# Selective scan with gated output and ternary layer: other places for the gate's sigmoid and product, two activations, and one exponential

**Profiler page.** One profiled execution on the slowest core, in us unless ns is written; L12 is line 12 of the kernel. 1 busy time (PEld: TensorE's weight loads), 2 busy tenths in 40 slices (PEclk: granted clock), 3 DMA queues, 4 the chain that ended last, 5 costly groups with the idle time before them and its releaser, 6 DMA issues. The chain is left out here.

```text
span 119.4 us, 1625 instructions; the slowest of 8 cores (118.1 to 119.4 us)
## 1 busy us (share of the span) xinstructions
PE 103.6 (87%) x456; PEld 76.5 (64%) x456; DVE 101.8 (85%) x268; ACT 84.9 (71%) x199; POOL 91.1 (76%) x60
## 2 busy tenths in 40 slices
PE   6999959968987799998694799976999999999980
PEld 6974126845767598586482685854678788679620
DVE  2068789999989999999991969999999998999481
ACT  4036777799999989999299955993999897201110
POOL 0009797799988999999999999497999995763300
PEclk9999999999999999999999679999999999999999
DMA  3986181189985740000000000000000000000004
GB/s 66 253 231 235 16 287 50 29 207 152 178 312 238 243 128 33 0 0 0 0 0 0 3 0 0 0 3 0 3 5 0 0 0 0 3 0 0 0 0 176
DMA packets 3531, 8.51 MB, mean 71 GB/s; under 512 B 273, under 2 KB 817, under 8 KB 3522
## 3 DMA queue, kind: packets, MB, share of 16 engines
q1 hardware_dynamic: 3522, 8.41, 25.2%
HBM read 7.85 MB, written 0.56 MB: 70 GB/s over the span
## 5 line engine op out<-in xcount | busy, mean ns | idle before, releaser
L343 POOL TENSOR_TENSOR drive<-du,b_rows 128x1024 f32<-128x1024 f32 x16 | 37.6, 2357 | 1.5 <-DVE du L834 1.1
L665 PE MATMUL early_drive<-diag_b,duT 128*128 128x256 f32 x128 | 34.0, 392 | 4.4 <-DVE early_decay L852 3.9
L497 ACT ACTIVATE decay<-own_delta,a_pos 128x256 f32<-128x256 f32 x64 | 29.5, 464 | 5.1 <-DVE weighted L873 3.0
L688 PE MATMUL y_sum<-weighted,front 128*128 128x256 f32 x128 | 32.8, 389 | 0.0
L357 POOL TENSOR_TENSOR weighted<-weighted,c_rows 128x1024 f32<-128x1024 f32 (+1 forms) x13 | 28.5, 2193 | 4.9 <-DVE weighted L873 4.8
L481 ACT ACTIVATE early_decay<-reach,a_pos 128x256 f32<-128x256 f32 x64 | 31.5, 497 | 0.0
L665 PEld LDWEIGHTS early_drive<-diag_b,duT 128*128 128x128 f32 x128 | 23.8, 195 | 10.8 <-DVE early_decay L852 5.9
L873 DVE TENSOR_TENSOR_SCAN weighted<-decay,drive 128x512 f32<-128x512 f32 x24 | 29.3, 1221 | 0.0
L688 PEld LDWEIGHTS y_sum<-weighted,front 128*128 128x128 f32 x128 | 24.6, 195 | 5.6 <-issue 2.5
L852 DVE SCALAR_TENSOR_TENSOR early_decay<-early_decay,early_drive 128x256 f32<-128x256 f32 x64 | 25.8, 417 | 1.7 <-PE early_drive L665 1.1
L802 DVE SCALAR_TENSOR_TENSOR conv<-decay,front,conv 128x511 f32<-128x511 f32 (+5 forms) x9 | 5.8, 658 | 5.4 <-ACT conv L433 5.2
(11 more groups left out here) (110 smaller groups left out, 147.1 us busy)
## 6 DMA issues: line engine op xcount, KB each, us to landing
c_rows<-bc_scratch SPq DMA_DIRECT2D x4, 512.0 KB, 15.6
b_rows<-bc_scratch SPq DMA_DIRECT2D x3, 512.0 KB, 11.8
w_ff<-in_w_ffn SPq DMA_DIRECT2D x1, 1024.0 KB, 7.9
gate<-in_rows SPq DMA_DIRECT2D x1, 1024.0 KB, 6.7
x1T<-in_xT SPq DMA_DIRECT2D x1, 512.0 KB, 19.2
out<-x1b SPq DMA_DIRECT2D x2, 256.0 KB, 2.0
front<-in_front SPq DMA_DIRECT2D x1, 450.5 KB, 7.0
front<-in_front SPq DMA_DIRECT2D x1, 397.0 KB, 4.0
```

Of the source, the lines that this page charges most:

```text
L343: pool.tensor_tensor(drive[:, group % DRIVE_RING], du[:, et % 2, BEFORE:].unsqueeze(1).broadcast_to([P, GN, OWN]), b_rows[:, g * GN:(g + 1 ...
L497: last = act.activation(decay[:, pair % DECAY_RING, half:half + OWN], own_delta[:, et % 2, :], ACT.Exp, scale=a_pos[:, et, n:n + 1])
L665: last = pe.matmul(early_drive[:, pair % 2, c * PN * P:(c + 1) * PN * P], duT[:, et % 2, c, :], diag_b[:, g, c, j:j + PN, :].rearrange("p ...
L688: last = pe.matmul(y_sum[:, 0:OWN], ident, weighted[:, group % WEIGHTED_RING, pair % PG * PN + i, :], start=False, stop=(p == NP - 1 and i ...
```

**Timings so far.**

| | us |
|---|---|
| median of 3 runs (lowest, highest) | 121.33 (120.84, 121.46) |
| the profiled execution | 121.2 |
| span of its slowest core, core 2 | 119.4 |
| spans of all cores | 118.1 to 119.4 |

**Task.**

```
x = x + ssm(context, layernorm(x))
x = x + einsum('bsi,oi->bso', layernorm(x), ternary(weight)) + bias

ssm(h, z):                             # 512 channels (DI), 16 states (DS)
  u = silu(causal_conv4(in_proj(h)) + conv_b)
  dt, B, C = x_proj(u)
  delta = softplus(dt_proj(dt) + b);  A = -exp(A_log)
  state[t] = exp(delta[t] * A) * state[t-1] + delta[t] * u[t] * B[t]
  y = sum_n state[t, n] * C[t, n] + D * u
  return y * silu(z)                   # z = layernorm(x): the gate
ternary(w): threshold 0.7 * mean|w| of each row, values -1, 0, 1
```

**Modification.** Four tables or places are edited; no instruction is added or taken away. The first half's sigmoid stages stand behind steps 18, 19, 21 and 24 instead of 19, 21, 25 and 27. Its product on POOL stands ahead of drive 8 instead of drive 9, so ahead of weighted 5 too. In the front, ScalarE does `silu_u(1)` and `tap(3)` before `absolute(0)`, which waits for w_ff. `a_pos` is made right behind `x_dbl` instead of between the two pieces of the first softplus.

```diff
-POOL_GATE_AT = (9, 12)
+POOL_GATE_AT = (8, 12)
...
-SIGMOID_AT = {19: (0, 0), 21: (0, 1), 25: (0, 2), 27: (0, 3), 34: (1, 0), 36: (1, 1), 38: (1, 2), 40: (1, 3)}
+SIGMOID_AT = {18: (0, 0), 19: (0, 1), 21: (0, 2), 24: (0, 3), 34: (1, 0), 36: (1, 1), 38: (1, 2), 40: (1, 3)}
...
             silu_u(0)
             tap(2)
-            absolute(0)
             silu_u(1)
             tap(3)
+            absolute(0)
             absolute(1)
...
             act.activation(x_dbl[0:2 * DS + DR, :], proj[0:2 * DS + DR, :], ACT.Copy).then_inc(s_x_dbl, 1)
+            act.activation(a_pos[:], a_log, ACT.Exp).then_inc(s_a_exp, 1)
             act.wait_ge(s_b_turned, 1)
...
                 logarithm(0, piece)
-                if piece == 0:
-                    act.activation(a_pos[:], a_log, ACT.Exp).then_inc(s_a_exp, 1)
```

**Estimate beforehand.** POOL's queue order, delaying VectorE's y, was taken as the bound. Core 2: 119.4 - 2.81 - 0.93 + 0.1 = 115.8; core 4, last: 118.5 - 2.32 + 0.1 = 116.3, plus 1.8 is 118.1; median 118.2, range 117.4 to 119.0.

**Outcome.** Faster: a run takes 2.6% less time than it did.

The median is 118.12 us (117.82 to 118.41, 4 runs), against 121.39 (120.84 to 121.56, 4 runs) of the kernel before beside it: a ratio of 0.9744, 95% interval 0.9719 to 0.9768. By this ratio it is 3.1 us less; the two medians lie 3.3 apart. The profiled execution took 117.91. Medians and ratios leave out two executions, 129.58 of the kernel before and 130.79 with the sigmoid alone, in which two cores of one die had a mean clock of 0.81 to 0.83. In lines that stand behind the a_log edit, the kernel after is one line shorter: `sum_early` is L851, `take_y` L898, `threshold` L933.

A forecast was written before the change was run, and what follows sets the result against it.

The forecast's parts named there:

- What bounds the kernel: VectorE carries the main loop; its large wait, 2.67 before y (L899) on core 2, comes from POOL's queue order, not work.
- Gate product at group 8: POOL's product ahead of drive 8 lets L899 start at 63.09, not 65.90: 2.81 gained on core 2, 2.32 on core 4.
- TensorE's clock: Without TensorE's 2.50 stand the clock stays up and step 34's wait goes: 0.93 more on core 2, nothing at clock 1.000.
- Sigmoid: ScalarE's stages at steps 18, 19, 21, 24: cost 0 to 0.3, taken as 0; margin 0.07 at step 23.
- What is late next: VectorE closes up on ScalarE at step 39, 72.11 against about 72.1: cost 0 to 0.3, 0.1 taken with the sigmoid's.
- Silu 1 and tap 3: In the front, ahead of Abs 0: loop start 0 to 0.6 earlier, taken as 0, as the chain hangs on POOL and w_ff.
- Sum: Core 4 ends last: 118.5 - 2.32 + 0.1 = 116.3; with 1.8 outside the span 118.1, and 118.2 for the median.
- (a): Rival, 117.3 to 117.8: cores less apart and the latest gains core 2's 3.6, or the front's gain comes through; chance 0.18.
- (b): Rival: ScalarE becomes what VectorE waits for at steps 23, 24 and 39, giving 118.7; chance 0.15.
- (c): Rival: TensorE's clock still falls on the last core through shorter standings before early_drive, 0.93 more, 119.1; chance 0.06.
- (d): Rival: the wait at L899 only changes its releaser and little is gained, 120 to 121; chance 0.03.
- (e): Rival: sigma after 64.55 holds POOL's queue ahead of drive 8; 2 us later gives 123.3; chance 0.02.

The follow-up runs named there:

- the sigmoid alone: Kernel before with only the first half's sigmoid stages moved to steps 18, 19, 21 and 24, the product still at group 9: 120.78, ratio 0.9989.
- the experiment with idle products: Kernel before with nine unused products of ones by ones on TensorE while it waits for y of tile 0: 120.87 over nine runs, ratio 1.0006.
- the product alone: Kernel before with only the first half's gate product moved to group 8, the sigmoid at its old steps: 118.62, 118.84, 120.11 and 120.24, ratio 0.9876.
- the kernel that took the waits ahead of it: Kernel after with ScalarE's rstd seed behind step 9 instead of 6 and without the three warming TensorE products of pair 8: 117.78 (6 runs).
- the front alone: Kernel before with only silu 1 and tap 3 ahead of Abs 0, a_log as before: 120.54 (12 runs) beside 121.0, ratio 0.9972.

**Why the prediction was right, and where not.**

**What bounds the kernel: right.** The wait before y was a queue order. Moved one place down it grew by a drive, moved up it went.

**Gate product at group 8: right.** The product starts at 59.54 on core 2 (59.91 forecast from the drive that stood there) and y follows step 30 without a wait. On the cores with a clock of 1.000 the rest of the span shrank by 2.1 to 2.3; 2.32 less the 0.1 was forecast. The cover is as computed: weighted 5 ends at 65.51 and is wanted at 68.89, 3.4 for 3.6.

**TensorE's clock: right.** Core 2's rest shrank by 3.7 (2.81 + 0.93 - 0.1 = 3.64), and the experiment with idle products separates the two. Four of the eight cores had it, though, not one; I took the size from core 2 and found it absent on cores 4 and 5.

**Sigmoid: right in its margin, too small in its worth.** The 0.07 at step 23 is 0.07 after. I priced the move as a cost of nothing and never asked what the product would do without it. My expectation for the product alone (118.1 to 118.5) failed by that: the last Exp no longer behind own_delta is 0.5 on VectorE's path once the large wait is gone. The prediction had the number, "from there is 0.52 earlier", and used it for step 39, so its sum held.

**What is late next: right.** Step 39 touches: 0.16 against the 0.1 taken.

**Silu 1 and tap 3: wrong in the step that reads** "a later start costs nothing, and an earlier one will buy nothing: this chain hangs on POOL and on w_ff". The forecast sign of it, "the threshold still ending 5.75 after half_sign starts", fails on seven cores of eight. VectorE, kernel after, core 1 and core 3: last pair of additions of the convolution, threshold, first step.

```profile
15.90 1.52 DVE L801 SCALAR_TENSOR_TENSOR conv<-early_drive,front,conv 128x510 f32<-128x510 f32 x2
17.91 0.17 DVE L933 TENSOR_SCALAR threshold<-abs_sum 128x4 f32<-128x4 f32 x1 [0.48 <-ACT abs_w L512]
...
23.33 0.43 DVE L808 SCALAR_TENSOR_TENSOR proj<-proj,ln_e 128x257 f32<-128x257 f32 x1
...
27.52 0.41 DVE L851 SCALAR_TENSOR_TENSOR early_decay<-early_decay,early_drive 128x256 f32<-128x256 f32 x1
```

```profile
16.05 1.52 DVE L801 SCALAR_TENSOR_TENSOR conv<-early_drive,front,conv 128x510 f32<-128x510 f32 x2
18.06 0.42 DVE L933 TENSOR_SCALAR threshold<-abs_sum 128x4 f32<-128x4 f32 x1 [0.48 <-ACT abs_w L512]
...
27.67 0.41 DVE L851 SCALAR_TENSOR_TENSOR early_decay<-early_decay,early_drive 128x256 f32<-128x256 f32 x1
```

The threshold takes 0.17 on one and 0.42 on the other, and yet the loop starts 11.62 after the pair of additions on both. On core 1 the statistics are done at 23.24, and ScalarE's ln_e, which log_max needs, at 23.30 (22.88 + 0.42). In the kernel before it is 11.61 or 11.62 on all eight cores, with thresholds of 0.32 to 0.54. So what comes last is the convolution, through x_dbl, e_abs and ln_e. What it waits for tap 3 (0.17 to 0.66 on six cores before) is gone on all 40 cores of the profiled executions of the five kernels with the edit.

That alone would have brought little, as the chain that the prediction looked at is close behind. Kernel before, core 2, ScalarE and VectorE:

```profile
22.86 0.42 ACT L455 ACTIVATE ln_e<-e_abs 128x257 f32<-128x257 f32 x1
...
23.31 0.43 DVE L809 SCALAR_TENSOR_TENSOR proj<-proj,ln_e 128x257 f32<-128x257 f32 x1
```

log_max starts 0.03 after ln_e (23.28) and 0.03 ahead of the end of the statistics (21.47 + 1.87 = 23.34); as it can overlap them by 0.08 (23.33 against 23.41 on core 0 of the kernel after), only about 0.06 is free. Seven of the eight cores are like this, and on all seven the pair of additions starts 3.21 after half_sign: both chains wait for w_ff, one through tap 3 behind Abs 0, the other through half_sign.

With the threshold held to 5.75, a convolution made earlier could start the loop 0.06 earlier, at 14.76 after half_sign instead of 14.82. Three cores with the edit show this case (threshold started at 5.14 to 5.16 and held; loop 14.75 to 14.77).

But on 22 of the 40 cores the earlier threshold started at 4.30 to 5.09, where it wasn't held, and on the 17 of them at full clock the loop starts 14.37 to 14.79 after half_sign. So the step failed twice: the convolution and not half_sign came last, by a little, and the threshold isn't held whenever it comes. The second is what lets the gain through.

Behind that, half_sign does set the start on the earliest cores, by its fourth instruction. VectorE, and POOL, kernel after, core 0:

```profile
20.86 0.75 DVE L937 SCALAR_TENSOR_TENSOR abs_w<-abs_w,threshold,half_sign 128x512 f32<-128x512 f32 x1 [0.79 <-POOL half_sign L398]
```

```profile
12.86 7.96 POOL L398 TENSOR_SCALAR half_sign<-w_ff 128x512 f32<-128x512 f32 x4 [1.50 <-DMA w_ff<-in_w_ffn]
```

The last of four multiplies waits until 12.86 + 7.96 = 20.82 for the fourth half_sign, and the loop starts 12.09 behind the pair instead of 11.61. The four half_sign take 7.96 here and 7.61 in the kernel before, as the fourth, beside VectorE's multiplies, takes 2.28 instead of 1.92. Of the 40 cores with the edit 9 look like this (12.08 to 12.38), 4 have 12.39 with TensorE's clock at 0.79 from 20 to 28, and 2 have both (12.32 and 12.39); of the 56 without the edit none and 3 (12.30 and 12.39). The early cores are cut back by half_sign, so little of the 0.6 is left over all. Why the clock falls there on single cores is open.

**Sum: right in size.** 116.3 + 1.8 was forecast for the profiled execution, 116.1 + 1.8 measured. Core 4, forecast at 116.3, has 115.9; 0.26 of the difference is its earlier loop start. The wait for tap 3 that is gone (0.38 there) can account for it, but starts differ by more than that from execution to execution.

**Rivals.** (a) names two ways to a lower time. The cores did come closer together, but the latest one gained 3.3 and not 3.6; the front's gain is there by itself and not told apart in the whole. (b) is seen at its own places: at step 39 without the sigmoid's move, at step 23 in the kernel that took the waits ahead of it. (c) is seen in the product alone. In the change (b) is reached by 0.16 at step 39, and (c) not at all. (d) is excluded, as the wait is gone. (e), a sigma that comes too late, wasn't tried; the product behind drive 9 shows only that a wait in this place comes back in full.

**What to carry to other kernels.**

If a wait is a queue order, price the move by the instruction that it passes, then compute for every other engine when it would be reached with the wait gone; a companion edit worth nothing today may be what keeps the next engine off the path. An operation that ends at a fixed distance from another engine's start is held, but that alone doesn't put it on the path: look for a constant distance between the loop's start and each of its inputs over all cores. Where two inputs both keep it, they share a source, and the core on which they part tells which comes last and by how much. To move one of them gains no more than the room to the other. On eight cores read the spans core by core, split at the loop's start, since the time is that of the latest.

**Unexpected in the hardware.**

**A small VectorE instruction is held at the edges of POOL's instruction, not through it.** POOL's four half_sign start 0, 1.91, 3.80 and 5.69 after the first, and the first three take 1.92 to 1.95 each. Over the 96 core executions of the 12 kernels profiled the threshold (128x4) started 3.97 to 6.12 behind the first:

```
start behind half_sign   cores   what it did
3.97, 4.02                2      ended at 4.43 to 4.44
4.30 to 5.09             22      0.17, free
5.14 to 5.54             58      ended at 5.74 to 5.75 (0.61 down to 0.21)
5.61 to 5.67              6      0.17, free
5.69 to 6.12              8      ended at 6.32 to 6.33 (0.63 down to 0.20)
```

VectorE of the front alone on core 2, where half_sign starts at 12.06 and the threshold at 5.75 behind it, so that it ends 6.32 behind it:

```profile
17.81 0.57 DVE L934 TENSOR_SCALAR threshold<-abs_sum 128x4 f32<-128x4 f32 x1 [0.48 <-ACT abs_w L512]
```

It is held when it starts in about the first 0.45 of a half_sign, or 0.6 to 0.2 before its end; it is free in between, and again in the last 0.1. The Trainium skill (SBUF — State Buffer, "SBUF: two separate sides") says that a VectorE instruction of the kinds that use the pair of ports shared with GpSimd (a two-port mode, or two inputs in SBUF) and a GpSimd one exclude each other, and that whichever starts first keeps the pair for its whole instruction. By that a threshold at 4.30, if it is of such a kind, would have been held to the end of the third half_sign, for 1.4. The 22 free ones speak against it, and the measurement decides. The prediction had seen only starts of 5.21 and 5.43, which look like the rule. What it is that both need at the edges is not shown.

**The length of a stand doesn't decide on the clock.** In the kernel before the stands of 1.92, 1.99, 1.99 and 2.50 ahead of `add_skip` took the clock down to 0.83 or so over ten us, and those of 1.97, 1.99, 2.00 and 2.01 on the four other cores didn't. With the product alone 1.85 did on cores 3 and 6, and 1.86 didn't on core 0. So nothing in these rows tells beforehand on which core a stand of about 2 us brings the clock down, and what a fall costs differs too: nothing on core 3, 0.81 to 0.93 in the kernel before, 1.8 on core 6. On eight cores the time pays for the worst of them.
